# Diagonals to VectorE, fillers without a wait, low parts dealt out anew, in a state-space and mixture-of-experts block on eight cores

## The chip, the cores and the metric

The program runs on all 8 cores of one Trainium2 chip, cores 0 to 3 on one die and 4 to 7 on the other. Each core takes half of one batch entry (128 of 256 time steps as its own, with the steps before them where it needs them), and the cores exchange nothing. The metric is the device time in microseconds of the slowest core. An engine is named as in the profile: PE is TensorE, PEld its weight load, DVE is VectorE, ACT is ScalarE, POOL is GpSimd, SP is SyncE, which here issues every DMA.

## The reference

```
x = x + ssm(ctx, z=layernorm(x))      # 4 x 256 x 256, ctx 4 x 256 x 128
x = x + ffn(layernorm(x))
ssm:  u      = silu(conv4(in_proj @ ctx) + b)            # 256 channels
      dt, B, C = x_proj @ u                              # 8, 16, 16 rows
      delta  = softplus(dt_proj @ dt + bias)
      state[c,n] = state[c,n] * exp(delta * A[c,n]) + delta * u * B[n]   # a scan over time
      y      = (sum_n state * C[n] + D * u) * silu(z)
ffn:  a shared expert and 8 routed experts (top 2 by softmax), each
      silu(x @ gate) * (x @ up) @ down, H = 256, I = 512; every expert is
      computed for every token and weighted
```

All is f32. To be accurate, the products with routed weights use three terms: each weight matrix is split in a high part (rounded to the fast f32 format) and a low part (weight minus high part), and the activations likewise: high by high, low by high, high by low.

## The kernel before

**Set-up.** SP loads the parameters in two parts (`par`), the small matrices `dtw`, then x and the first weights. TensorE first runs fillers (`keep_warm`, L317 to L323): matmuls of a tile of ones whose results nobody reads. Then come the input projection (L328), the taps of the convolution on ScalarE and VectorE (L591, L790), tanh and u (L599, L795), and the products that give dt and B (`add_step`, L355). ScalarE makes b_t (B by time) and delta; `turn_u(k)` transposes u, `step_u(k)` on VectorE makes du_t = delta * u for one half k of the channels.

**Units.** The 256 channels x 16 states are 8 units (k, g): channel half k and group g of 4 states. For a unit, `drives(u)` on TensorE multiplies du_t by diagonal matrices diag_b that hold B, which turns them back to channels and scales them at once (8 matmuls, into one of two PSUM pairs, so it waits for scan u-2). The diagonals are made once for each group by `b_diagonals` on GpSimd (L720 to L726), and serve both channel halves. ScalarE makes the decays (L615, four exponentials, a ring of 3 buffers), VectorE runs the scan (L824, in halves at L847 for the first and the last unit), GpSimd multiplies by C (`parts`, L739), and `add_states(u)` on TensorE adds the four products by transposes into PSUM. A scan waits for the part of the unit three before it. C reaches GpSimd by way of DRAM: VectorE writes c_rows (L872), SP waits for it, sends it (`c_wire`) and loads it back to all partitions in four transfers (`c_all`, L299). SP's queue holds most weight loads behind these.

**Hand-over.** After unit 7 TensorE adds the last states, VectorE gates y and makes the new x (L841, L889), TensorE turns and centres it (`turn_x1`, `centre`), ScalarE copies it out (xc_t, L657). Two of ScalarE's high-part splits (L573) lie between the units, and three lie ahead of the copies. Five fillers stand in TensorE's queue after scan 6 (L444 to L446), two more ahead of the last states.

**Experts.** Step i (0 to 8, 0 is the shared expert) has gate and up products (`project`), and in step i TensorE also turns the hidden tile of step i-1 (`turn`) and does the down product of step i-2 (`down`). ScalarE does tanh, the high parts of weights and of the hidden tile. VectorE's queue in step i is: gated(i), hid(i), then a low part of a weight if DVE_LOWS has one for i (two copies to PSUM and two subtractions, L983 and L985), then hid_lo(i-1) (L991). GpSimd does all other low parts (L730), one after the other, from the end of the units on. The order of each engine is that of the program text; nothing is scheduled at run time but by semaphores. Two down matrices are loaded over diag_b and used whole (`PLAIN_DOWNS`).

Of the kernel before, what the change touches and what calls it, by code (L numbers as in the profile page):

```python
# [7 lines left out]
BF16 = mybir.dt.bfloat16  # L8
ALU = mybir.AluOpType
# [3 lines left out]
P = 128  # L13
# [11 lines left out]
I = 512  # L25
# [5 lines left out]
NG = 4  # L31
GROUPS = NS // NG
UNITS = [(k, g) for k in range(KH) for g in range(GROUPS)]
BLOCKS = WIN // P
# [33 lines left out]
PLAIN = {PLACE[i, DOWN]: n for n, i in enumerate(PLAIN_DOWNS)}  # L68
SPLITS = [n for n in range(MATS) if n not in WHOLE and n not in PLAIN]
TURN = {n: j for j, n in enumerate(SPLITS)}  # L70
DVE_LOWS = {2: PLACE[2, DOWN], 3: PLACE[5, UP], 4: PLACE[4, DOWN], 5: PLACE[7, UP], 6: PLACE[6, DOWN], 7: PLACE[7, DOWN]}
DVE_TURNS = [TURN[DVE_LOWS[i]] for i in sorted(DVE_LOWS)]
POOL_TURNS = [j for j in range(len(SPLITS)) if j not in DVE_TURNS]
FETCH = WHOLE + SPLITS[:RAW] + sorted(PLAIN) + SPLITS[RAW:]
# [34 lines left out]
def build(nc, xz, xo, params, dt_w, weights, c_wire, out):  # L109
    with ExitStack() as stack:  # L110
        def sb(name, shape, dt=F32):
            return stack.enter_context(nc.sbuf_tensor(name, shape, dt))

        def sem(name):
            return stack.enter_context(nc.semaphore(name))
# [20 lines left out]
        wg = par[:, C_WG:C_END].rearrange("p (k e) -> p k e", k=KH)  # L136


        filler = sb("filler", [P, I], BF16)
        eps = sb("eps", [P, 1])  # L140
        ones = sb("ones", [P, P])
        a_neg = sb("a_neg", [P, KH * NS])
# [93 lines left out]
        whole_in = [sem(f"whole_in{m}") for m in (GATE, UP)]  # L236
        out_stored = sem("out_stored")

        filler_set, dtw_zeroed, eps_set, ones_set, zeros_set = sem("filler_set"), sem("dtw_zeroed"), sem("eps_set"), sem("ones_set"), sem("zeros_set")
        b_cols_done, map_made, map_done = sem("b_cols_done"), sem("map_made"), sem("map_done")  # L240
        a_exp_done, a_neg_done = sem("a_exp_done"), sem("a_neg_done")
        d_half_done, diag_d_done = sem("d_half_done"), sem("diag_d_done")
# [3 lines left out]
        tanh_u_done, u_done = sem("tanh_u_done"), sem("u_done")  # L246
        xdbl_done, ut_done = sem("xdbl_done"), sem("ut_done")
        c_rows_done, c_copied = sem("c_rows_done"), sem("c_copied")
        b_t_done, half_diag_done, diag_b_done = sem("b_t_done"), sem("half_diag_done"), sem("diag_b_done")
        dtp_done, delta_done, du_done, turned_done = sem("dtp_done"), sem("delta_done"), sem("du_done"), sem("turned_done")  # L250
        half_decay_done, half_drive_done = sem("half_decay_done"), sem("half_drive_done")
        decay_done, drive_done, scan_done = sem("decay_done"), sem("drive_done"), sem("scan_done")
# [63 lines left out]
        def _(pe):  # L316
# [2 lines left out]
                for _ in range(count):  # L319
                    nc.tensor.matmul(bank_of[:, 0:cols], filler[:, 0:P], filler[:, 0:cols], start=True, stop=True)  # L320

            pe.wait_ge(filler_set, 1)
            keep_warm(7)  # L323


            pe.wait_ge(par_in, 16)
# [35 lines left out]
            add_step(0, 0)  # L362
            pe.wait_ge(u_done, KH)
            add_step(0, 1).then_inc(dtp_done, 1)
            turn_u(0)
            add_step(1, 0)
            add_step(1, 1).then_inc(dtp_done, 1)
            turn_u(1)
            pe.wait_ge(par2_in, 16)
            for k in range(KH):  # L370
# [11 lines left out]
            def drives(u):  # L382

                k, g = UNITS[u]
                pe.wait_ge(du_done, k + 1)
                if u >= 2:
                    pe.wait_ge(scan_done, u - 1)
                some = NG // 2
                for half in range(2):
                    pe.wait_ge(*((half_diag_done, 1) if u == 0 and half == 0 else (diag_b_done, g + 1)))  # L390
                    to = ps_drive[1 - u % 2][:, half * I:(half + 1) * I].rearrange("p (n b t) -> p n b t", n=some, b=BLOCKS)
                    first = g * NG + half * some
                    for b in range(BLOCKS):
                        mm = nc.tensor.matmul(to[:, :, b, :], du_t[:, k, b, :], diag_b[:, b, first:first + some, :],  # L394
                                              start=(b == 0), stop=True, skip_group_check=True)
                    if u == 0 and half == 0:
                        mm.then_inc(half_drive_done, 1)
                mm.then_inc(drive_done, 1)
# [29 lines left out]
            for u in range(len(UNITS)):  # L428
                if u + 2 < len(UNITS):
                    drives(u + 2)  # L430
                if 1 <= u <= GROUPS - 1 or u >= GROUPS + 2:
                    add_states(u - 1)
                if u == GROUPS + 1:
                    add_states(u - 2)
                    pe.wait_ge(decay_done, GROUPS)
                    skip(1)
                    pe.wait_ge(gate2_done, 1)
                    for t, of in enumerate((z, gate2)):
                        for k in range(KH):
                            mm = nc.tensor.matmul(ps_gt[:, k * P:(k + 1) * P], of[:, k, :], ident, start=(t == 0 and k == 0),  # L440
                                                  stop=(t == 1), is_transpose=True, skip_group_check=True)
                    mm.then_inc(gt_done, 1)
                    add_states(u - 1)
                if u == len(UNITS) - 2:  # L444
                    pe.wait_ge(scan_done, len(UNITS) - 1)
                    keep_warm(5)  # L446
            def turn_x1(k):

                nc.tensor.matmul(ps_xct[k][:, 0:P], xo_sb[:, k * P:(k + 1) * P], ident, start=True, stop=False, is_transpose=True,
# [117 lines left out]
        def _(act):  # L567
# [55 lines left out]
            for u, (k, g) in enumerate(UNITS):  # L623
                act.wait_ge(turned_done, k + 1)
                decays(u)
                for _ in range(HI_IN_UNIT[u]):
                    split_hi(split)
                    split += 1
                if u == 0:
                    act.wait_ge(eps_set, 1)  # L630
                    act.wait_ge(zmv_done, 1)
                    variance_log(slice(0, KH))
                    inverse_root(slice(0, KH), 1)
                if u == GROUPS - 1:
                    tables("exp_and_others")
                if u == GROUPS:
                    act.wait_ge(c_in[GROUPS - 1], 16)
                    nc.scalar.copy(ps_c, c_all[:, NS - NG // 2:, :].rearrange("p n t -> p (n t)")).then_inc(c_copied, 1)
                if u == GROUPS + 1:
                    act.wait_ge(shift_done, 1)  # L640
                    act.wait_ge(xz_in, 16)
                    for half in range(KH):
                        nc.scalar.activation(z[:, half, :], xz_sb[:, half, 0:OWN], ACT.Identity, bias=shift[:, half:half + 1],
                                             scale=root[:, half:half + 1]).then_inc(z_done, 1)
                    act.wait_ge(z_done, KH)
                    nc.scalar.activation(tanh_z[:, :, :], z[:, :, :], ACT.Tanh, scale=0.5).then_inc(tanh_z_done, 1)
# [41 lines left out]
        def _(pool):  # L688
# [67 lines left out]
            pool.wait_ge(b_t_done, 1)  # L756
            b_diagonals(0, NG // 2).then_inc(half_diag_done, 1)
            b_diagonals(NG // 2, NG // 2).then_inc(diag_b_done, 1)
            for g in range(1, GROUPS):
                b_diagonals(g * NG, NG).then_inc(diag_b_done, 1)  # L760
            parts(0)
            parts(1)
# [12 lines left out]
        def _(dve):  # L775
# [5 lines left out]
                ins.then_inc(chain, 1)  # L781
                dve.wait_ge(chain, links[chain.name])

            nc.vector.memset(filler[:, :], 1.0).then_inc(filler_set, 1)  # L784
            for k, j in TAP_ORDER:
                if j == 1:
                    dve.wait_ge(tap0_done, k + 1)
# [24 lines left out]
            def step_u(k):  # L812
                dve.wait_ge(ut_done, k + 1)
                dve.wait_ge(delta_done, k + 1)
                nc.vector.scalar_tensor_tensor(out=du_t[:, k, :, :], in0=ps_ut[k], scalar=0.5,
                                               in1=delta_t[:, k, :, :], op0=ALU.mult, op1=ALU.mult).then_inc(du_done, 1)

            def scan(u):

# [48 lines left out]
                half_scan(u, 1).then_inc(scan_done, 1)  # L868

            step_u(0)  # L870
            dve.wait_ge(xdbl_done, 1)
            nc.vector.tensor_scalar(c_rows[:, :], ps_xdbl[0:NS, 0:OWN], 0.5, None, ALU.mult).then_inc(c_rows_done, 1)  # L872
            step_u(1)
            dve.wait_ge(zeros_set, 1)
            early_scan()
            for u in range(1, len(UNITS) - 1):
# [176 lines left out]
```

## Time and profile before

| | us |
|---|---|
| median of 3 runs (lowest, highest) | 88.78 (86.85, 88.87) |
| profiled execution, its own time | 87.74 |
| its span on the slowest core, core 1 | 85.9 |
| spans of the other cores | 84.4 to 85.0 |
| busy on core 1: PE, DVE, ACT, POOL | 78.0, 63.9, 60.5, 62.5 |

The profile follows one execution on the slowest core. The span runs from the first to the last instruction; the execution's own time also holds what lies around it. An engine's busy time is the sum of its instructions; the idle time ahead of an instruction is given with what ended it. Ends of matmuls are modelled and overlap, so spacings are taken from start to start. In the chain of waits each step is followed back to what released it, so its pieces add up to the span.

### The profile page before, as it was taken

The numbers are of one execution on the slowest core, as the hardware profiler recorded it, in microseconds if no ns is written. First come the engines' busy times: TensorE is split into PE (matmuls) and PEld (weight loads), VectorE is DVE, ScalarE is ACT, GpSimd is POOL, SyncE is SP. The second block draws the span as 40 slices with busy tenths as digits, with TensorE's granted clock in tenths as the row PEclk, the third lists the DMA queues.
The fourth block names the chain that finished last, engine by engine and source line by source line (L and its number), as shares of the span: only waits on it lengthen the run. The fifth ranks groups of instructions, "written<-read, shape, count | busy, mean of one in ns | idle before, by whom it ended". The sixth has DMA issues, their size and how long they took to land.

```text
span 85.9 us, 1311 instructions; the slowest of 8 cores (84.4 to 85.9 us)
## 1 busy us (share of the span) xinstructions
PE 78.0 (91%) x420; PEld 62.5 (73%) x420; DVE 63.9 (74%) x113; ACT 60.5 (70%) x105; POOL 62.5 (73%) x55
## 2 busy tenths in 40 slices
PE   3999499598999899999999999999999999798870
PEld 1477287386888688765688988889797988677860
DVE  2019682869999999657887669997999939999630
ACT  5025759999999986999579989479893989332200
POOL 5000749999688959999999999999999696550000
PEclk9999999999999999999999999999999999999998
DMA  1698930398999995967768677848999930000001
GB/s 15 162 213 252 342 122 10 70 129 189 334 322 322 349 374 191 402 204 204 179 210 227 214 233 229 246 51 322 236 280 347 397 120 0 0 0 0 0 0 61
DMA packets 5366, 16.23 MB, mean 189 GB/s; under 512 B 600, under 2 KB 1256, under 8 KB 5360
## 3 DMA queue, kind: packets, MB, share of 16 engines
q1 hardware_dynamic: 5360, 16.16, 62.9%
q8 instruction: 3, 0.05, 0.2%
q14 instruction: 3, 0.02, 0.1%
HBM read 16.02 MB, written 0.14 MB: 188 GB/s over the span
## 4 chain that ended last, share of the span: by engine, by line
PE 66%; DVE 10%; DMA 8%; POOL 6%; issue 4%; ACT 3%; SPq 0%; DVEq 0%; ACTq 0%; POOLq 0%
PE drives L394 13%; PE bank L505 11%; PE drives L505 11%; DMA par<-params 8%; PE drives L548 7%; POOL diag_b L723 5%; PE bank L519 4%; PE bank L416 4%; PE drives L527 4%; DVE state L824 3%; PE drives L485 2%; PE bank L485 2%; PE drives L320 2%; PE bank L355 2%; DVE drives L983 2%
## 5 line engine op out<-in xcount | busy, mean ns | idle before, releaser
L730 POOL TENSOR_TENSOR w_lo<-w_raw,w_hi 128x1024 fp32r<-128x1024 f32 x17 | 40.1, 2391 | 2.3 <-ACT w_hi L573 2.3
L573 ACT CAST w_hi<-w_raw 128x1024 fp32r<-128x1024 f32 x23 | 23.7, 1054 | 0.1
L394 PE MATMUL drives<-diag_b,du_t 128*128 128x256 f32 x64 | 15.5, 384 | 1.5 <-POOL diag_b L723 0.9
L394 PEld LDWEIGHTS drives<-diag_b,du_t 128*128 128x128 f32 x64 | 11.4, 190 | 4.0 <-issue 2.6
L824 DVE TENSOR_TENSOR_SCAN state<-decay,drives 128x1024 f32<-128x1024 f32 x6 | 13.4, 2275 | 0.8 <-PE drives L394 0.8
L615 ACT ACTIVATE decay<-bank,a_neg 128x255 f32<-128x255 f32 x32 | 12.4, 494 | 0.0
L671 ACT ACTIVATE decay<-drives,half_scale 128x512 f32<-128x512 f32 x9 | 6.2, 691 | 7.6 <-PE drives L505 7.4
L983 DVE COPY drives<-w_hi 128x512 f32<-128x512 f32 x12 | 8.3, 693 | 3.5 <-ACT w_hi L573 3.3
L739 POOL TENSOR_TENSOR part<-state,c_all 128x512 f32<-128x512 f32 x7 | 8.9, 1275 | 1.9 <-issue 0.9
L723 POOL TENSOR_TENSOR diag_b<-par,b_t 128x512 f32<-128x512 f32 (+1 forms) x10 | 8.3, 869 | 1.1 <-ACT b_t L603 1.1
L985 DVE TENSOR_TENSOR w_lo<-w_raw,drives 128x512 fp32r<-128x512 f32 x12 | 8.3, 688 | 0.4
L585 ACT ACT_TABLE_LOAD x6 | 7.7, 1283 | 0.8 <-PEq L1045 0.7
L320 PE MATMUL drives<-filler 128*128 128x512 bf16 (+1 forms) x18 | 6.2, 468 | 1.6 <-DVE filler L784 1.4
L963 DVE SCALAR_TENSOR_TENSOR decay<-decay,drives 128x512 f32<-128x512 f32 x9 | 6.1, 681 | 1.4 <-ACT decay L671 1.4
L681 ACT CAST hid_hi<-bank 128x512 fp32r<-128x512 f32 x7 | 4.1, 588 | 4.2 <-PE bank L519 4.2
L972 DVE SCALAR_TENSOR_TENSOR state<-decay,wts,bank 128x512 f32<-128x512 f32 x9 | 6.7, 748 | 0.4
L790 DVE SCALAR_TENSOR_TENSOR conv<-drives,par,conv 128x256 f32<-128x256 f32 x6 | 2.6, 480 | 4.9 <-ACT conv L591 4.8
L519 PE MATMUL bank<-par,state 128*128 128x128 f32 x36 | 5.5, 273 | 0.6 <-DVE state L972 0.6
L505 PE MATMUL drives<-w_hi,xc_hi 128*128 128x512 f32 x16 | 5.9, 447 | 0.0
L519 PEld LDWEIGHTS bank<-par,state 128*128 128x128 f32 x36 | 4.4, 139 | 2.0 <-DVE state L972 0.8
L696 POOL TENSOR_SCALAR step_map<-par 128x32 f32<-128x32 f32 x1 | 0.3, 298 | 7.4 <-DMA par<-params 7.4
L847 DVE TENSOR_TENSOR_SCAN state<-decay,drives 128x512 f32<-128x512 f32 x4 | 4.7, 1208 | 1.3 <-ACT decay L615 1.3
(130 smaller groups left out, 146.1 us busy)
## 6 DMA issues: line engine op xcount, KB each, us to landing
w_raw<-weights SPq DMA_DIRECT2D x23, 512.0 KB, 8.2
w_whole<-weights SPq DMA_DIRECT2D x2, 512.0 KB, 8.5
c_all<-c_wire SPq DMA_DIRECT2D x4, 256.0 KB, 6.9
diag_b<-weights SPq DMA_DIRECT2D x2, 512.0 KB, 4.9
par<-params SPq DMA_DIRECT2D x1, 262.5 KB, 3.0
xz_sb<-xz SPq DMA_DIRECT2D x1, 256.0 KB, 7.3
xo_sb<-xo SPq DMA_DIRECT2D x1, 128.0 KB, 7.1
out<-result SPq DMA_DIRECT2D x1, 128.0 KB, 1.7
```

What stands on the lines that cost most here:

```text
L320: nc.tensor.matmul(bank_of[:, 0:cols], filler[:, 0:P], filler[:, 0:cols], start=True, stop=True)
L394: mm = nc.tensor.matmul(to[:, :, b, :], du_t[:, k, b, :], diag_b[:, b, first:first + some, :], start=(b == 0), stop=True, skip_group_check ...
L505: mm = nc.tensor.matmul(out_bank, x[:, k, :], w[s][:, k * I:(k + 1) * I], start=(t == 0), stop=(t == len(todo) - 1))
L519: mm = nc.tensor.transpose(ps_hid[i % 2][:, c * P:(c + 1) * P], hid[i % 2][:, c * P:(c + 1) * P], ident)
L573: nc.scalar.copy(w_hi[j % SPLIT][:, :], w_raw[j % RAW][:, :]).then_inc(w_hi_done, 1)
L615: ins = nc.scalar.activation(decay[u % RING][:, n, 1:], ps_delta[k][:, 1:WIN], ACT.Exp, scale=a_neg[:, c:c + 1])
L723: ins = nc.gpsimd.tensor_tensor(diag_b[:, b, first:first + some, :], ident.unsqueeze(1).to_broadcast([P, some, P]), b_t[:, b, first:first ...
L730: return nc.gpsimd.tensor_tensor(w_lo[j % SPLIT][:, :], w_raw[j % RAW][:, :], w_hi[j % SPLIT][:, :].bitcast(F32), ALU.subtract)
L739: nc.gpsimd.tensor_tensor(part[u % PARTS][:, :, :], state[u % RING][:, :, OWN:], c_all[:, g * NG:(g + 1) * NG, :], ALU.mult).then_inc(part ...
L824: nc.vector.tensor_tensor_scan(state[u % RING][:, :, :].rearrange("p n t -> p (n t)"), decay[u % RING][:, :, :].rearrange("p n t -> p (n t ...
L983: nc.vector.tensor_copy(ps_moved, w_hi[j % SPLIT][:, cols].bitcast(F32)).then_inc(hi_moved, 1)
L985: nc.vector.tensor_tensor(w_lo[j % SPLIT][:, cols], w_raw[j % RAW][:, cols], ps_moved, ALU.subtract).then_inc(dve_lo_done, 1)
```

## The change

- Group 1 of the diagonals is no longer made by GpSimd but by VectorE, in two instructions that read B straight from PSUM (`unit1_diagonals`), after both step_u and c_rows, ahead of the first scan. drives of group 1 wait for a semaphore of its own.
- step_u(1) goes ahead of c_rows on VectorE; turn_u(0) goes behind both add_step(1) on TensorE; the variance logarithm of ScalarE goes from unit 0 to unit 1.
- The fillers read a constant of the program's preamble, broadcast over the columns, in place of a tile that VectorE sets. The first ones are eight in place of seven, and wait for nothing.
- The five fillers after scan 6 are gone, with the wait ahead of them.
- VectorE has no low part in step 6. In step 7 it does that of down(6), which it did in step 6; that of down(7), which it did in step 7, goes to GpSimd.

```diff
 TURN = {n: j for j, n in enumerate(SPLITS)}
-DVE_LOWS = {2: PLACE[2, DOWN], 3: PLACE[5, UP], 4: PLACE[4, DOWN], 5: PLACE[7, UP], 6: PLACE[6, DOWN], 7: PLACE[7, DOWN]}
+DVE_LOWS = {2: PLACE[2, DOWN], 3: PLACE[5, UP], 4: PLACE[4, DOWN], 5: PLACE[7, UP], 7: PLACE[6, DOWN]}
 DVE_TURNS = [TURN[DVE_LOWS[i]] for i in sorted(DVE_LOWS)]
...
         wg = par[:, C_WG:C_END].rearrange("p (k e) -> p k e", k=KH)
-        filler = sb("filler", [P, I], BF16)
+        filler = nc.const_aps.tensor(1.0, [P, I], BF16)
         eps = sb("eps", [P, 1])
...
                     nc.tensor.matmul(bank_of[:, 0:cols], filler[:, 0:P], filler[:, 0:cols], start=True, stop=True)
-            pe.wait_ge(filler_set, 1)
-            keep_warm(7)
+            keep_warm(8)
             pe.wait_ge(par_in, 16)
...
             add_step(0, 1).then_inc(dtp_done, 1)
-            turn_u(0)
             add_step(1, 0)
             add_step(1, 1).then_inc(dtp_done, 1)
+            turn_u(0)
             turn_u(1)
...
                 for half in range(2):
-                    pe.wait_ge(*((half_diag_done, 1) if u == 0 and half == 0 else (diag_b_done, g + 1)))
+                    if g == 1:
+                        pe.wait_ge(unit1_diag_done, BLOCKS)
+                    elif u == 0 and half == 0:
+                        pe.wait_ge(half_diag_done, 1)
+                    else:
+                        pe.wait_ge(diag_b_done, max(g, 1))
                     to = ps_drive[1 - u % 2][:, half * I:(half + 1) * I].rearrange("p (n b t) -> p n b t", n=some, b=BLOCKS)
...
                     add_states(u - 1)
-                if u == len(UNITS) - 2:
-                    pe.wait_ge(scan_done, len(UNITS) - 1)
-                    keep_warm(5)
             def turn_x1(k):
...
                     split += 1
-                if u == 0:
+                if u == 1:
                     act.wait_ge(eps_set, 1)
...
             b_diagonals(NG // 2, NG // 2).then_inc(diag_b_done, 1)
-            for g in range(1, GROUPS):
+            for g in range(2, GROUPS):
                 b_diagonals(g * NG, NG).then_inc(diag_b_done, 1)
...
                 dve.wait_ge(chain, links[chain.name])
-            nc.vector.memset(filler[:, :], 1.0).then_inc(filler_set, 1)
             for k, j in TAP_ORDER:
...
                                                in1=delta_t[:, k, :, :], op0=ALU.mult, op1=ALU.mult).then_inc(du_done, 1)
+            def unit1_diagonals():
+
+                some = slice(NG, 2 * NG)
+                dve.wait_ge(b_t_done, 1)
+                dve.wait_ge(delta_done, 1)
+                dve.wait_ge(par2_in, 16)
+                for b in range(BLOCKS):
+                    nc.vector.scalar_tensor_tensor(out=diag_b[:, b, some, :], in0=ps_bt[:, b, some].unsqueeze(2).to_broadcast([P, NG, P]),
+                                                   scalar=1.0 if b else live, in1=ident.unsqueeze(1).to_broadcast([P, NG, P]),
+                                                   op0=ALU.mult, op1=ALU.mult).then_inc(unit1_diag_done, 1)
+
             def scan(u):
...
             step_u(0)
+            step_u(1)
             dve.wait_ge(xdbl_done, 1)
             nc.vector.tensor_scalar(c_rows[:, :], ps_xdbl[0:NS, 0:OWN], 0.5, None, ALU.mult).then_inc(c_rows_done, 1)
-            step_u(1)
+            unit1_diagonals()
             dve.wait_ge(zeros_set, 1)
...
```

## Rows read from the trace of the kernel before

**Rows 1.** Spans by core: us, mean granted TensorE clock.
```profile
core 1: 85.9 us, clock 0.997
...
core 3: 85.0 us, clock 1.000
```
**Rows 2.** The chain that ended last, share of the span by engine.
```profile
PE 66%; DVE 10%; DMA 8%; POOL 6%; issue 4%; ACT 3%; SPq 0%; DVEq 0%; ACTq 0%; POOLq 0%
```
**Rows 3.** The chain in order of time, core 1: start us, us, what.
```profile
1.89 7.16 DMA par<-params
...
12.08 4.33 POOL diag_b L723 x6
...
16.54 1.98 PE drives L394 x8
...
33.76 1.08 PE drives L320 x5
34.84 0.44 PE bank L416 x4
```
**Rows 4.** Timeline, core 1, set-up: start, us, instruction, [idle before, releaser].
```profile
0.72 1.28 ACT L585 ACT_TABLE_LOAD   x1 [0.72 <-PEq L1045]
...
1.44 3.17 PE L320 MATMUL drives<-filler 128*128 128x512 bf16 x7 [1.44 <-DVE filler L784]
...
4.40 1.93 PE L328 MATMUL drives<-par 128*128 128x259 f32 x4
...
13.70 1.89 PE L394 MATMUL drives<-diag_b,du_t 128*128 128x256 f32 x8
13.74 0.40 DVE L815 SCALAR_TENSOR_TENSOR du_t<-bank,delta_t 128x256 f32<-128x256 f32 x1
...
15.44 2.33 DVE L847 TENSOR_TENSOR_SCAN state<-decay,drives 128x512 f32<-128x512 f32 x2 [1.30 <-ACT decay L615]
```
**Rows 5.** Timeline, core 0, the same projection.
```profile
4.40 1.05 PE L328 MATMUL drives<-par 128*128 128x259 f32 x4
```
**Rows 6.** Costliest groups of the page: busy, mean ns of one, idle before.
```profile
L963 DVE SCALAR_TENSOR_TENSOR decay<-decay,drives 128x512 f32<-128x512 f32 x9 | 6.1, 681 | 1.4 <-ACT decay L671 1.4
```
**Rows 7.** Timelines of VectorE, ScalarE and GpSimd, core 1, units.
```profile
18.54 13.36 DVE L824 TENSOR_TENSOR_SCAN state<-decay,drives 128x1024 f32<-128x1024 f32 x6 [0.77 <-PE drives L394]
...
23.09 1.57 ACT L615 ACTIVATE decay<-bank,a_neg 128x255 f32<-128x255 f32 x4
...
27.55 1.55 ACT L615 ACTIVATE decay<-bank,a_neg 128x255 f32<-128x255 f32 x4
...
22.47 1.28 POOL L739 TENSOR_TENSOR part<-state,c_all 128x512 f32<-128x512 f32 x1 [0.84 <-DMA c_all<-c_wire]
```
**Rows 8.** Timeline of ScalarE, core 1, hand-over.
```profile
34.62 2.94 ACT L573 CAST w_hi<-w_raw 128x1024 fp32r<-128x1024 f32 x3
37.47 0.66 ACT L657 COPY xc_t<-drives 128x128 f32<-128x128 f32 x2
```
**Rows 9.** Timelines of TensorE, VectorE and GpSimd, core 1, last steps.
```profile
67.41 0.72 PE L548 MATMUL drives<-w_hi,hid_hi 128*128 128x256 f32 x4
...
68.90 0.62 PE L505 MATMUL drives<-w_hi,xc_hi 128*128 128x512 f32 x2
...
72.05 0.72 PE L548 MATMUL drives<-w_hi,hid_hi 128*128 128x256 f32 x4
...
74.32 0.39 PE L505 MATMUL drives<-w_hi,xc_hi 128*128 128x512 f32 x1
...
77.47 0.72 PE L548 MATMUL drives<-w_hi,hid_hi 128*128 128x256 f32 x4
...
79.87 0.66 PE L519 MATMUL bank<-par,state 128*128 128x128 f32 x4 [0.64 <-DVE state L972]
...
70.21 0.69 DVE L983 COPY drives<-w_hi 128x512 f32<-128x512 f32 x1 [1.53 <-ACT w_hi L573]
...
73.94 2.40 POOL L730 TENSOR_TENSOR w_lo<-w_raw,w_hi 128x1024 fp32r<-128x1024 f32 x1 [1.60 <-ACT w_hi L573]
```

More of the change, by code:

```diff
@@ L237, in build @@
         out_stored = sem("out_stored")
-        filler_set, dtw_zeroed, eps_set, ones_set, zeros_set = sem("filler_set"), sem("dtw_zeroed"), sem("eps_set"), sem("ones_set"), sem("zeros_set")
+        dtw_zeroed, eps_set, ones_set, zeros_set = sem("dtw_zeroed"), sem("eps_set"), sem("ones_set"), sem("zeros_set")
         b_cols_done, map_made, map_done = sem("b_cols_done"), sem("map_made"), sem("map_done")
@@ L248, in build @@
         c_rows_done, c_copied = sem("c_rows_done"), sem("c_copied")
-        b_t_done, half_diag_done, diag_b_done = sem("b_t_done"), sem("half_diag_done"), sem("diag_b_done")
+        b_t_done, half_diag_done, diag_b_done, unit1_diag_done = sem("b_t_done"), sem("half_diag_done"), sem("diag_b_done"), sem("unit1_diag_done")
         dtp_done, delta_done, du_done, turned_done = sem("dtp_done"), sem("delta_done"), sem("du_done"), sem("turned_done")
```

## The prediction

> **What bounds the kernel now.** I read the spans by core first: core 1 is the slowest at 85.9 us, core 3 stands at 85.0 [rows 1]. The profiled execution took 87.74 us, so 1.84 us lie around the span; it is 1.04 us below the median of the runs shown (88.78) and inside their 86.85 to 88.87. Then the chain of waits: TensorE carries 66% of it [rows 2], so what can be gained lies where TensorE isn't what is waited for. The chain in order of time shows four such places. In the set-up the second part of the parameters lands only at 9.05 us on this core (1.89 + 7.16), and GpSimd works on diagonals from 12.08 for 4.33 us before the drives of unit 1 run at 16.54. At the hand-over to the experts five filler matmuls take 1.08 us [rows 3]. In the tail TensorE waits twice for VectorE, which comes below. The experts between, from 38 to 72 us, are TensorE back to back, and the change touches nothing in them.
>
> **First fillers.** They waited for a memset of VectorE until 1.44; ScalarE, whose first instruction waits for nothing, started at 0.72, and I let TensorE do the same. Seven fillers took from 1.44 to 4.40 [rows 4], 0.42 each; eight from 0.72 end at about 4.1, 0.3 earlier. Where the parameters are in by then, the projection starts 0.3 earlier, and the array may be at full pace sooner: core 0 did the four projection matmuls in 1.05 us [rows 5], core 1 in 1.93 [rows 4]. But on core 1 none of that reaches the chain: ScalarE's exponential of a_log waits for the parameters until 9.05, and tanh is queued behind it. I take 0. Ends: 0 here, 0.3 + 0.88 = 1.2 for the head of a core that has its parameters early; and on the other side, if a filler that reads the constant were twice as long (0.42 more, eight times), the projection would start 3 us late. Nothing speaks for that, and it is left to the slow cases. The removed memset (0.5 us or so of an idle VectorE) has no other reader.
>
> **turn_u(0) behind add_step(1), step_u(1) ahead of c_rows.** A group of four transposes holds the chain for 0.44 us [rows 3], so the two that move let delta(1), the table load and all decays start 0.22 earlier. du(0) comes some 0.35 later, covered by the turn of delta that precedes drives(0) at 13.70. step_u(1) (0.40, before at 13.74) [rows 4] fills time in which VectorE waited for c_rows' input, so c_rows keeps its place; so do, behind it on SP's queue, c_wire, the four c_all transfers and the weight loads.
>
> **Diagonals of group 1 on VectorE.** No such instruction is in the trace. The nearest is the 128x512 scalar_tensor_tensor with one PSUM operand, 681 ns [rows 6]; the other end is GpSimd's rate for the same product, 4.33 us for four halves and two wholes [rows 3], 1.08 a whole. I take 0.68, as engine and form are the same: 1.36 for two. VectorE was idle for 1.30 ahead of its half scans at 15.44 [rows 4], and step_u(1) out of the way frees 0.3 more: the diagonals run from about 13.8 to 15.15. The half scans could start at 15.22, 0.22 earlier with their decays, so they are just covered; at 1.08 each they would start at 15.95, and the front would gain 0.2 in all. GpSimd has two instructions less, so groups 2 and 3 come 2 us earlier.
>
> **What the scans gain.** drives(0) end at 15.59 (13.70 + 1.89) [rows 4], drives(1) follow at once and end near 17.4, and scan 0, two halves of 2.33 together from 15.22, ends at 17.55. Scan 1 starts there and not at 18.54 [rows 7]: 0.95 to be had. Then something else is late. Scans run every 13.36 / 6 = 2.227 us [rows 7], so scan 4 started at 25.22 and scan 6 at 29.67; their decays ended at 24.66 and 29.10 [rows 7]. That is slack of 0.56 and 0.57, plus the 0.22: 0.78. (The variance logarithm moves from unit 0 to unit 1, ahead of both, and changes no sum.) GpSimd's second part waited for c_all until 22.47 and takes 1.28 [rows 7]; it is done at 23.75, and scan 4 needs it at 24.27 at the earliest: enough on this core, by half a microsecond. I take **0.75** out of 0 to 0.95.
>
> **The five fillers.** Without them TensorE is up to 1.08 earlier [rows 3], but not alone: ScalarE copies xc_t at 37.47, straight behind three splits from 34.62 (2.94 us) [rows 8] that hang on the gate's transposes, and these on the last drives. ScalarE therefore moves by the scans' 0.75 and no more. The fillers count **0**, covered by the three splits; 1.08 more if that cover were gone. The price is a gap of about 0.9 us in TensorE's work ahead of the shared expert.
>
> **Low parts.** A down product takes 1.49 us from its first matmul to the next projection when nothing is late (67.41 to 68.90). That of expert 5 took 2.27 (72.05 to 74.32), as hid_lo(5) stood in VectorE's queue behind a low part that waited 1.53 for its high part and began at 70.21. With step 6 empty hid_lo(5) runs near 68.7: 0.78 back. That of expert 6 took 2.40 to the next transposes (77.47 to 79.87), since hid(8) was behind a low part too: 0.91 back, if VectorE keeps up [rows 9]. In the old clock: tanh(7) and up(7) are ready by 72, the low part of 6 takes four passes of 0.7 from 72.7 to 75.6, then hid_lo(6), gated(8) and hid(8) end at 77.6, and TensorE asks at 78.2. GpSimd gets the low part of down(7). It had idled 1.60 before its last one, and one takes 2.40 [rows 9]: the last ends 0.8 later, near 77.1, and is wanted past 80. No load waits for either. Together **1.69**; the lower end is the one idle time of 0.64 before expert 8's transposes [rows 9].
>
> Sum: 0 + 0.75 + 0 + 1.69 = 2.44; a span of 85.9 - 2.44 = 83.5 and a time of **85.3 us**. Core 3, at 85.0 with the same tail and a front gain of 0.5 or more, ends near 82.8, so core 1 still ends last.
>
> **The clock in that gap.** On core 1 TensorE still ran the projection at 0.48 us a matmul from 4.40 to 6.33, its lower level, after fillers from 1.44; core 0 had 0.26 from 4.40 on [rows 4, 5]. So getting back takes 3.0 to 4.9 us, and a fall costs half of that, 1.5 to 2.5. Against a fall stand the drives at 16.54: they follow a wait of nearly a microsecond and take 1.98 for eight [rows 3], as drives(0) did (1.89) [rows 4]. I count 0. The Trainium skill (TensorE: Matmul & The Clock Gate, Part 1) says that the slow clock is the default and activity releases it; if this gap were enough by that rule, the sum would come out at 86.8 to 87.8. It is a rival, priced from the rows above.
>
> **Rivals.**
> - *The clock falls at the hand-over.* For: five matmuls fewer, a gap where none was. Against: the drives at 16.54. 85.3 + 1.5 to 2.5 gives 86.8 to 87.8. It makes the kernel slower than before once the low level lasts over 4.9 us (half is 2.44); a second fall in the head would pass 89.5. 10%, half of it slower than before by over 2%.
> - *The scans gain nothing*: c_all and the parts, a decay, or a slow read of PSUM takes the place of the diagonals. For: GpSimd waited for c_all at 22.47 [rows 7]. Against: half a microsecond of slack. 87.74 - 1.69 = 86.05. 13%.
> - *Only the first stall of the tail goes*, as the low part of 6 at step 7 still holds up hid(8). For: 0.6 of slack is little. Against: two queue entries fewer ahead of it. 85.3 + 0.91 = 86.2. 12%.
> - *No core has its parameters late and the head gains too*: 85.0 - 0.3 - 0.5 - 1.69 = 82.5, or 84.3 us. For: core 3. 15%.
> - That the fillers don't begin earlier after all changes nothing on core 1, so it is no case of its own.
> - The forecast: 50%.
>
> **Numbers.** The range reaches down to the head case with a little of the scans' 0.95 (84.0) and up over the two cases with a lost gain, the median's distance from the profiled run (85.3 + 1.04 = 86.3) and the cheap end of the clock case: 87.0. About 2%, here 1.75 us, is what a measurement tells from no change. Nine tenths of the forecast lie beyond it, all of the head case, and a third of the two cases with a lost gain (1.69 and 1.53 us): 0.45 + 0.15 + 0.08 = 0.68 faster, 0.05 slower, 0.27 within.
>
> **What would show it.** drives(0) and drives(1) touch, and unit 0's scans are followed by unit 1's with no wait; a decay releases scan 4 or 6 after a short idle time; xc_t still comes straight behind the third split; TensorE has no idle time in the down products of 5 and 6; the last low part ends near 76. Wrong would be: expert matmuls of 512 columns at double the spacing after the hand-over, a scan that waits for GpSimd by more than 0.3 us, idle time before expert 8's transposes, or a low part of GpSimd that TensorE waits for.

## The result, and the profile after

The changed kernel takes 84.88 us (median of 4; 84.5 in the profiled execution), against 88.14 (median of 4) before; the ratio is 0.9734, 95% interval 0.9674 to 0.9794. An execution in which cores of one die run at a lower clock takes longer (89.3 us, one of the four of the changed kernel) and is left out of the ratios, and the two of 88.8 and 88.9 before are at that level. So a third of the 3.3 us between the two medians is not the change: beside the experiments below, the kernel before has a median of 87.0 twice, and of 87.4 the third time (87.0 without its two longest). What the change gives is 2.1 to 2.3 us. Likewise, of the 3.24 us between the two profiled executions, about 0.85 is the late transfer of the parameters that core 1 had before and no core had after.

The spans of the changed kernel by core (us, mean granted clock), fastest and slowest:

```profile
core 2: 81.4 us, clock 1.000
...
core 4: 82.7 us, clock 1.000
```

On the page of core 4, the chain's shares by engine, the scans, GpSimd's parts and its low parts (busy us, mean ns | idle before, releaser):

```profile
PE 65%; POOL 12%; ACT 9%; issue 7%; DVE 4%; POOLq 0%; ACTq 0%
...
L731 POOL TENSOR_TENSOR w_lo<-w_raw,w_hi 128x1024 fp32r<-128x1024 f32 x18 | 42.5, 2397 | 0.3 <-ACT w_hi L574 0.3
...
L835 DVE TENSOR_TENSOR_SCAN state<-decay,drives 128x1024 f32<-128x1024 f32 x6 | 13.6, 2282 | 1.0 <-POOL part L740 0.8
...
L740 POOL TENSOR_TENSOR part<-state,c_all 128x512 f32<-128x512 f32 x7 | 8.8, 1276 | 4.4 <-DMA c_all<-c_wire 3.8
```

TensorE's share hardly moved ([rows 2] had 66%), but GpSimd's doubled (6% before), and it is no longer there for the diagonals alone: it stands in the chain with the parts, which waited 3.8 us for c_all. The chain in order of time (start, us, what):

```profile
0.76 3.57 PE drives L320 x8
...
10.78 5.51 POOL diag_b L724 x8
16.29 2.62 issue
...
18.95 1.28 POOL part L740
20.23 1.91 issue
...
22.18 1.26 POOL part L740
...
33.17 2.94 ACT w_hi L574 x3
36.11 0.17 ACT xc_t L658
36.28 0.14 issue
36.41 1.10 PE drives L486 x2
```

The two pieces called issue, 2.62 and 1.91, are GpSimd on its way to a part: in its timeline it waits 1.85 and 1.95 us there for c_all, and the rest of the first piece is still the diagonals, which are in the chain only as what came ahead on its queue. Later the three splits and the copy of xc_t follow, and behind 36.41 the chain is TensorE up to the last addition: neither wait of the tail is left. The units on core 4, all engines (start, us, instruction [idle before, releaser]):

```profile
12.39 3.62 PE L398 MATMUL drives<-diag_b,du_t 128*128 128x256 f32 x16
12.43 1.33 DVE L825 SCALAR_TENSOR_TENSOR diag_b<-bank,par 128x512 f32<-128x512 f32 x2
...
13.91 2.33 DVE L858 TENSOR_TENSOR_SCAN state<-decay,drives 128x512 f32<-128x512 f32 x2
...
16.16 6.71 DVE L835 TENSOR_TENSOR_SCAN state<-decay,drives 128x1024 f32<-128x1024 f32 x3
...
22.18 1.26 POOL L740 TENSOR_TENSOR part<-state,c_all 128x512 f32<-128x512 f32 x1 [1.95 <-DMA c_all<-c_wire]
...
23.47 2.29 DVE L835 TENSOR_TENSOR_SCAN state<-decay,drives 128x1024 f32<-128x1024 f32 x1 [0.61 <-POOL part L740]
...
25.98 2.29 DVE L835 TENSOR_TENSOR_SCAN state<-decay,drives 128x1024 f32<-128x1024 f32 x1 [0.23 <-POOL part L740]
...
28.48 2.29 DVE L835 TENSOR_TENSOR_SCAN state<-decay,drives 128x1024 f32<-128x1024 f32 x1 [0.21 <-PE drives L398]
```

The reader is to see two things. The diagonals do what they were meant to: two instructions in 1.33 us, just done when the half scans start, drives(0) and drives(1) as one run of 16, scan 1 straight behind scan 0 where [rows 7] had 0.77 of idle time. And from scan 4 on it is given back: scan 4 (23.47) waits 0.61 for the part of unit 1, scan 5 waits 0.23 for the next part, which is late behind it, and scan 6 waits 0.21 for its drives, which stand in TensorE's queue behind the product of that part. That is 1.05 us in three waits. On core 0, whose c_all landed earlier, scan 4 waits for its decay instead, and scans 5 and 6 for nothing:

```profile
22.75 6.73 DVE L835 TENSOR_TENSOR_SCAN state<-decay,drives 128x1024 f32<-128x1024 f32 x3 [0.38 <-ACT decay L616]
```

The tail, TensorE and GpSimd on core 4, which answer to [rows 9]:

```profile
70.60 0.72 PE L549 MATMUL drives<-w_hi,hid_hi 128*128 128x256 f32 x4
...
72.09 0.62 PE L506 MATMUL drives<-w_hi,xc_hi 128*128 128x512 f32 x2
...
75.24 0.72 PE L549 MATMUL drives<-w_hi,hid_hi 128*128 128x256 f32 x4
...
76.73 0.60 PE L520 MATMUL bank<-par,state 128*128 128x128 f32 x4
...
66.11 9.52 POOL L731 TENSOR_TENSOR w_lo<-w_raw,w_hi 128x1024 fp32r<-128x1024 f32 x4 [0.30 <-ACT w_hi L574]
```

Both down products take 1.49 us now (72.09 - 70.60, 76.73 - 75.24), where they took 2.27 and 2.40. From the shared expert's first matmul to the end of the span it is 82.7 - 36.41 = 46.3 us; before it was 85.9 - 37.87 = 48.0 on core 1.

The stage ahead of the experts is best read as a distance that no core's luck with the parameters enters: from the first product of u (the step products, L355 before) to the shared expert's first matmul. Worked out from the timelines of every core:

```
                     core 0      1      2      3      4      5      6      7   us
before                27.49  27.66  27.48  27.49  27.48  27.48  27.48  27.47
changed               26.77  26.99  26.78  26.77  27.33  26.77  26.86  26.76
changed, after_again  27.48  27.12  26.77  26.76  26.91  27.53  26.90  27.63
diag_undone           27.49  27.49  27.50  27.48  27.49  27.49  27.48  27.49
c_first               26.76  26.80  26.75  26.80  26.75  26.80  26.76  26.77
```

### The profile page after: what moved, and what is told of

The parts are those of the page before. It is cut to its first block, busy times and chain, and to the rows that moved or that the text cites. A ratio compares the mean times of both kernels' runs of the same rounds, so it can differ in the third digit from the quotient of the medians.

```text
span 82.7 us, 1300 instructions; the slowest of 8 cores (81.4 to 82.7 us)
## 1 busy us (share of the span) xinstructions
PE 76.7 (93%) x416; PEld 61.4 (74%) x416; DVE 61.6 (74%) x110; ACT 60.2 (73%) x105; POOL 62.4 (75%) x54
## 3 DMA queue, kind: packets, MB, share of 16 engines
q1 hardware_dynamic: 5360, 16.16, 65.5%
## 4 chain that ended last, share of the span: by engine, by line
PE 65%; POOL 12%; ACT 9%; issue 7%; DVE 4%; POOLq 0%; ACTq 0%
PE bank L506 14%; PE drives L506 13%; PE drives L549 12%; POOL diag_b L724 7%; PE bank L520 5%; POOL part L740 5%; PE drives L398 4%; PE drives L320 4%; PE drives L528 4%; ACT w_hi L574 4%; DVE conv L790 3%; ACT L586 3%; PE drives L486 2%; PE bank L486 2%; PE bank L420 1%
## 5 line engine op out<-in xcount | busy, mean ns | idle before, releaser
L731 POOL TENSOR_TENSOR w_lo<-w_raw,w_hi 128x1024 fp32r<-128x1024 f32 x18 | 42.5, 2397 | 0.3 <-ACT w_hi L574 0.3
L724 POOL TENSOR_TENSOR diag_b<-par,b_t 128x256 f32<-128x256 f32 (+1 forms) x8 | 6.3, 826 | 2.9 <-ACT b_t L604 2.9
L995 DVE COPY drives<-w_hi 128x512 f32<-128x512 f32 x10 | 6.9, 692 | 2.0 <-ACT w_hi L574 1.8
L997 DVE TENSOR_TENSOR w_lo<-w_raw,drives 128x512 fp32r<-128x512 f32 x10 | 6.9, 687 | 0.3
L320 PE MATMUL drives<-const-bfloat16-1.0 128*128 128x512 bf16 (+1 forms) x14 | 5.4, 510 | 1.3 <-PEq L1057 0.8
L420 PE MATMUL bank<-par,part 128*128 128x128 f32 x32 | 5.0, 279 | 0.9 <-POOL part L740 0.8
L1003 DVE TENSOR_TENSOR hid_lo<-bank,hid_hi 128x512 fp32r<-128x512 f32 x7 | 4.8, 685 | 1.3 <-ACT hid_hi L682 1.2
L420 PEld LDWEIGHTS bank<-par,part 128*128 128x128 f32 x32 | 3.6, 140 | 2.6 <-POOL part L740 2.1
```

What stands on the lines that cost most here:

```text
L420: mm = nc.tensor.matmul(ps_y[k][:, 0:P], part[u % PARTS][:, n, :], ident, start=False, stop=(g == GROUPS - 1 and n == NG - 1), is_transpos ...
L724: ins = nc.gpsimd.tensor_tensor(diag_b[:, b, first:first + some, :], ident.unsqueeze(1).to_broadcast([P, some, P]), b_t[:, b, first:first ...
L731: return nc.gpsimd.tensor_tensor(w_lo[j % SPLIT][:, :], w_raw[j % RAW][:, :], w_hi[j % SPLIT][:, :].bitcast(F32), ALU.subtract)
```

## The experiments

**after_again**: the changed kernel once more, beside the last three experiments.

> The changed kernel itself, on the chip and beside the runs of before that the next three kernels have. All theories: 84.9 us, 0.974 of before.

Measured: 84.95 us, ratio 0.9758 (0.9703 to 0.9813), an interval that reaches past 0.98 where the first one did not. Its cores are the third line of the table.

The theory after the first trace of the changed kernel: the low parts give 1.7 us; the diagonals give 0.7 on a core whose c_all lands early and next to nothing on one where it lands late, and the slowest core is one of the latter; the five fillers were covered; the first fillers give 0.3. Rivals are in each expectation. Where nothing else is said, an experiment starts from the changed kernel.

**low_undone**: the low parts dealt out as before.

```diff
-DVE_LOWS = {2: ..., 5: PLACE[7, UP], 7: PLACE[6, DOWN]}
+DVE_LOWS = {2: ..., 5: PLACE[7, UP], 6: PLACE[6, DOWN], 7: PLACE[7, DOWN]}
```

> The changed kernel with the low parts dealt out as before (VectorE has one in step 6 and one in step 7 again, GpSimd 17 in all). My theory: the two waits of the tail come back and cost 1.7 us (0.78 + 0.91), so this is 86.6 us where the changed kernel has 84.9, and from the shared expert's first matmul to the end it takes 48.0 us again and not 46.3. Rival, that part of the tail's gain came from elsewhere (an earlier start, fewer instructions on VectorE): at most 1.0 us slower than the changed kernel, 85.9 or less.

Measured: 86.62 us (7 runs), 1.74 above the changed kernel's 84.88; ratio to before 0.9944 (0.9923 to 0.9966). Both waits are back, here on core 7:

```profile
72.62 0.74 PE L549 MATMUL drives<-w_hi,hid_lo 128*128 128x256 f32 x4 [0.50 <-DVE hid_lo L1003]
...
78.75 0.66 PE L520 MATMUL bank<-par,state 128*128 128x128 f32 x4 [0.64 <-DVE state L984]
```

Before, core 1 had 0.51 at the first of these places and 0.64 at the second [rows 9]. From the shared expert's first matmul to the end it takes 48.0 to 48.2 us on every core, as before. Everything else in the change together is worth the remaining 0.3 to 0.7 us (the interval of the ratio, on 87.0).

**diag_undone**: the diagonals of group 1 on GpSimd, c_rows ahead of step_u(1).

```diff
-                    if g == 1:
-                        pe.wait_ge(unit1_diag_done, BLOCKS)
-                    elif u == 0 and half == 0:
+                    if u == 0 and half == 0:
...
-                        pe.wait_ge(diag_b_done, max(g, 1))
+                        pe.wait_ge(diag_b_done, g + 1)
...
-            for g in range(2, GROUPS):
+            for g in range(1, GROUPS):
...
-            step_u(1)
             dve.wait_ge(xdbl_done, 1)
...
-            unit1_diagonals()
+            step_u(1)
```

> The changed kernel with the diagonals of group 1 on GpSimd and c_rows ahead of step_u(1), as before; the other moves stay. My theory: scan 1 comes about 1.0 us later on every core, but the slowest core loses less, because on a core whose c_all lands late the scans were held up by the parts anyway: 0.2 to 0.7 us slower than the changed kernel, 85.1 to 85.6. Rival A, the prediction as it stands (0.75 on the slowest core, with no loss to c_all): 85.6 to 85.8. Rival B, c_all takes it all: within 0.1 of the changed kernel's 84.9.

Measured: 84.86 us, ratio 0.9759 (0.9721 to 0.9797). That is rival B, or the low end of mine: 0.0 by the medians, 0.2 by the ratios. VectorE, TensorE and again VectorE on core 5:

```profile
13.91 2.33 DVE L856 TENSOR_TENSOR_SCAN state<-decay,drives 128x512 f32<-128x512 f32 x2 [1.07 <-ACT decay L614]
15.23 1.96 PE L396 MATMUL drives<-diag_b,du_t 128*128 128x256 f32 x8 [0.95 <-POOL diag_b L722]
...
17.23 2.29 DVE L833 TENSOR_TENSOR_SCAN state<-decay,drives 128x1024 f32<-128x1024 f32 x1 [1.00 <-PE drives L396]
```

Scan 1 comes 1.1 us later (17.23 against 16.16 on a core with the same 9.07 of head), as expected, and yet the time is the same. The table says why: all cores are at 27.48 to 27.50, the worst cores of the changed kernel at 27.33 to 27.63. The diagonals speed up the cores that don't end last.

**five_back**: the five fillers after scan 6.

```diff
+                if u == len(UNITS) - 2:
+                    pe.wait_ge(scan_done, len(UNITS) - 1)
+                    keep_warm(5)
```

> The changed kernel with the five fillers after scan 6 back. My theory: they are covered by ScalarE's three splits ahead of the xc_t copies; TensorE has 0.9 us of idle time in two pieces there now, so 1.08 us of fillers cost 0 to 0.2 us: 84.9 to 85.1. Rival, they were on the path: 0.7 to 1.1 us slower, 85.6 to 86.0. Rival, the clock gains by them: expert matmuls of 512 columns would be slower without them; both are at 0.22 us spacing by my theory.

Measured: 84.85 us, ratio 0.9743 (0.9708 to 0.9777): nothing, as the prediction had it. From the shared expert's first matmul to the end its core 0 takes 83.3 - 37.01 = 46.3 us, as the kernel without the fillers does, so the clock gains nothing by them either. Its 28.0 us up to there (37.01 - 8.97) is the longest of any core of these runs and not the fillers' doing: its scans waited 0.35, 0.89 and 0.23 us for parts, and from the start of its last scan to the expert it takes 5.72 us (37.01 - 31.29), where core 4 of the changed kernel takes 5.73 (36.41 - 30.68).

**head_undone**: the tile of ones, its memset, and seven first fillers behind them.

```diff
-        filler = nc.const_aps.tensor(1.0, [P, I], BF16)
+        filler = sb("filler", [P, I], BF16)
...
-            keep_warm(8)
+            pe.wait_ge(filler_set, 1)
+            keep_warm(7)
...
+            nc.vector.memset(filler[:, :], 1.0).then_inc(filler_set, 1)
```

> The changed kernel with the tile of ones, VectorE's memset and seven first fillers that wait for it, as before. My theory: the projection starts at 4.40 again instead of 4.12, and step_map's products 0.3 us later on each core, with more on a core where the clock rises later: 0.3 us slower on average, 85.2, and 0 on a core whose second part of the parameters is late. Rival, the clock's rise sooner is what counts: over 0.5 us slower, 85.4 or more. Rival, nothing: the parameters' transfer sets the time on the slowest core, 84.9.

Measured: 85.21 us, ratio 0.9779 (0.9728 to 0.983): 0.33 slower by the medians, with intervals that overlap. In the trace the products of u start at 9.35 on the cores with the slow projection and not at 9.07, which is the 0.28 by which the projection itself is later (4.40, 4.12). With 1.74, 0.0 to 0.2, 0 and 0.33 the parts add up to 2.1 to 2.3, the whole; the last of them is the least certain as a time, and rests on the 0.28 of the trace.

**c_first**: SP holds back seven weight loads until the second c_all transfer has landed.

```diff
                         sp.dma_start(c_all[:, some, :], ...).then_inc(c_in[g], 16)
+                    sp.wait_ge(c_in[1], 16)
```

> The changed kernel with one wait more on SP: the seven weight loads that stand behind the c_all transfers are issued only when the second c_all transfer has landed. My theory: the wait that took the place of the diagonals is c_all, slowed by those loads; held back, they let the first c_all land 3 us after its issue and the second 4, no scan waits for GpSimd's parts on any core, scan 4 waits 0.4 for its decay on all, and the shared expert starts 26.8 us after the products of u on each core where it was 26.8 to 27.3: 0.4 us faster than the changed kernel, 84.4, with a smaller spread of cores. Rival A, the weights then come too late for the splits ahead of the experts: slower than 85.2, with ScalarE idle before a split. Rival B, c_all is slow by itself (its 512-byte rows to 128 partitions) and not by the loads: landing times unchanged, 84.9 to 85.5.

Measured: 84.16 us (84.1 to 84.18), ratio 0.9677 (0.9662 to 0.9691), 0.5 to 0.7 us faster than the changed kernel and steadier than any other. GpSimd's first two parts on the slowest core, core 1, where its scan 4 waits 0.40 for a decay:

```profile
17.64 1.27 POOL L741 TENSOR_TENSOR part<-state,c_all 128x512 f32<-128x512 f32 x1 [0.55 <-DMA c_all<-c_wire]
20.26 1.27 POOL L741 TENSOR_TENSOR part<-state,c_all 128x512 f32<-128x512 f32 x1 [1.35 <-DMA c_all<-c_wire]
```

The second part can start at 20.26, and on core 4 of the changed kernel at 22.18. My 3 and 4 us to landing were too short for this core (the first transfer was issued at 13.92 and its part starts 3.7 us later; for the second it is nearly 6 us), yet it is soon enough: every core is at 26.75 to 26.80 in the table. The time from issue to landing of the slowest of the four transfers is 4.1 to 6.5 us over the eight cores, and 5.0 to 8.2 in the changed kernel. So the loads behind c_all are what made it too late for scan 4; they are not all of its time.

**diag_undone_c_first**: both edits.

> The changed kernel with its weight loads held back until the second c_all transfer has landed, and the diagonals of group 1 on GpSimd again. It says what the diagonals are worth where c_all isn't late. My theory: 0.7 us, what is left of the 0.95 when scan 4 waits for its decay: this kernel is at 84.85 where the held-back one is at 84.16. Rival, the diagonals are worth nothing even then: 84.2. The unheld pair showed 0.0 to 0.2.

Measured: 84.87 us against 84.16, all cores at 27.47 to 27.49 from the products of u to the expert. So the diagonals are worth 0.7 us where c_all isn't late (0.8 by the ratios), the term of the prediction (0.75), and holding the loads back is worth nothing without them (84.87, 84.86). Each move alone gives 0 to 0.2; together 0.7.

**hi4**: two splits of ScalarE ahead of the xc_t copies.

```diff
-HI_FIRST = 5
+HI_FIRST = 4
```

> The changed kernel with two splits of ScalarE ahead of the xc_t copies and not three (HI_FIRST 4; the third comes in step 0 of the experts). My theory: these splits are what holds the hand-over, so the copies follow TensorE's transposes at once, the 0.6 us of idle time ahead of the shared expert goes, and the kernel is 0.5 to 0.6 us faster, 84.3, unless the extra 1.0 us of ScalarE in the experts' first steps is waited for. Rival A, it is: no gain, with TensorE idle before a product of step 1 or 2. Rival B, the transposes or the statistics of x hold the hand-over: within 0.1 of 84.9.

Measured: 84.09 us (83.69 to 84.88), ratio 0.9645 (0.9622 to 0.9667): 0.8 us, where I had 0.5 to 0.6. ScalarE on core 1:

```profile
32.63 2.00 ACT L574 CAST w_hi<-w_raw 128x1024 fp32r<-128x1024 f32 x2
...
34.53 0.27 ACT L658 COPY xc_t<-drives 128x128 f32<-128x128 f32 x1
...
35.08 0.27 ACT L658 COPY xc_t<-drives 128x128 f32<-128x128 f32 x1 [0.29 <-PE drives L455]
```

The first copy still comes right behind the splits, and only the second one waits for TensorE. On cores with an early c_all the stage is 25.85 us, 0.92 less than 26.77. I had taken it that the shared expert needs all of TensorE's centring behind it, but its first matmul needs the first copy only. The profiled execution is the slowest of the five (84.88) for a reason of its own, in the waits of its slowest core, core 7 (total us, times, longest):

```profile
ACT w_hi L574 <- DMA w_raw<-weights: 3.6, 3, 2.2
```

On that core weights came late in the experts: 83.1 - 35.17 = 47.9 us there against 46.3 or 46.4 on the other seven. That this split order makes it more frequent is neither shown nor ruled out.

**hi4_five**: the five fillers with two splits.

> The same with two splits ahead of the copies, and the five fillers back as well. My theory: with the cover gone the fillers are on the path; of their 1.08 us, 0.3 fall into idle time that TensorE has before the last turn of x, so 0.6 to 0.9 us slower than the same kernel without them, 85.0 to 85.2. Rival, TensorE had them hidden behind GpSimd's or VectorE's last parts: as fast as without them. This tells whether their removal was worth nothing or only covered.

Measured: 84.57 us, ratio 0.9721 (0.9706 to 0.9737), 0.5 to 0.7 us slower than hi4. TensorE and ScalarE on core 5:

```profile
32.29 1.25 PE L320 MATMUL drives<-const-bfloat16-1.0 128*128 128x512 bf16 x5
...
36.01 0.27 ACT L661 COPY xc_t<-drives 128x128 f32<-128x128 f32 x1 [0.70 <-PE drives L458]
```

Now ScalarE waits 0.70 for TensorE. On cores with an early c_all the stage takes 26.63 to 26.74 us, 0.8 to 0.9 more than in hi4. So the same five matmuls cost nothing behind three splits and 0.5 to 0.7 by the times behind two: their removal was covered, not worthless.

**no_first**: no first filler at all, one execution.

```diff
-            keep_warm(8)
```

> The changed kernel without any first filler: TensorE begins with the projection when the parameters are in. My theory: the projection starts at about 3.8 and not 4.1, but at 0.43 to 0.48 us a matmul, and so do the products of the set-up up to about 7 us; the head is 0.5 to 1.0 us longer and the time 85.4 to 86.0. Rival, the fillers buy nothing as the head waits for transfers and VectorE's taps: 84.6 to 85.0.

Measured: 84.74 us, so by the time it is the rival. The trace is less plain. TensorE and ScalarE on core 6, the last to end:

```profile
3.85 2.09 PE L326 MATMUL drives<-par 128*128 128x259 f32 x4 [3.85 <-DMA par<-params]
5.18 0.56 ACT L591 ACTIVATE conv<-drives,par 128x256 f32<-128x256 f32 x1 [3.18 <-PE drives L326]
...
7.44 1.92 PE L336 MATMUL bank<-dtw,ones 128*128 128x128 f32 x8
```

The projection takes 2.09 us for its four matmuls on every core, twice the 1.04 of the quickest cores with fillers, and near the 1.93 of core 1 in [rows 4]. The profile gives a granted clock of 1.00 for these stretches, so that this is the lower of the clock's two levels (1.2 and 2.4 GHz) is read from the doubled time and not from that figure. It starts when the parameters are in, 3.3 to 3.9 us on the eight cores, where the fillers hold it until 4.12 on most. ScalarE gets its input at 5.18, and at 5.30 on core 4 of the changed kernel. But what follows is slow too (the eight small products of `dtw` at 7.44 take 1.92, and 1.05 on core 4 of the changed kernel), and the products of u start at 8.5 to 10.0, 9.11 on average, against 8.3 to 9.1 and 8.76. So the head is longer, by 0.35 us on average and 0.9 on the slowest core, as half of my theory said. The time doesn't show it here because on core 6, with 9.98, no scan waited for a part (26.65 from there to the expert), while in the changed kernel the last core is one of a late c_all (9.08 and 27.33). One execution can't say what the fillers are worth in time.

**c_first_hi4** and **c_first_hi3**: held-back loads with two splits; and the same with the split of unit 3 moved into the experts too.

```diff
-HI_IN_UNIT = [0, 0, 0, 1, 0, 0, 1, 0]
-HI_FIRST = 5
+HI_IN_UNIT = [0, 0, 0, 0, 0, 0, 1, 0]
+HI_FIRST = 3
```

> Held-back weight loads and two splits ahead of the xc_t copies together. My theory: the two gains lie in different stages and add up (0.5 to 0.7 and 0.8): 83.4 us, 0.959 of before. Rival, the loads held back are late for ScalarE's splits in step 0 and 1: no better than 84.1.

> Held-back weight loads, no split in unit 3 and HI_FIRST 3, so still two splits ahead of the copies, and one ScalarE split less ahead of decay 4. My theory: the wait of scan 4 for its decay (0.4 us on each core) goes and the scans run back to back: 0.2 to 0.4 us below c_first_hi4, 83.1, unless the two splits that now fall into step 0 are waited for. Rival: they are, TensorE idles in the second or third step of the experts: 83.4 or more.

Measured: 83.43 us, ratio 0.9588 (0.9533 to 0.9644), and 82.96 us, ratio 0.9546 (0.948 to 0.9611). The first is the sum expected; the second move gives 0.4 to 0.5 more, where I had 0.2 to 0.4. In it six scans run without a gap, here on core 5:

```profile
16.31 13.37 DVE L836 TENSOR_TENSOR_SCAN state<-decay,drives 128x1024 f32<-128x1024 f32 x6
```

It is 2.0 us below the changed one beside which it ran, 4.0 below the 87.0 of before.

## Why the prediction was right, and where it was not

The forecast was 85.3 us in 84.0 to 87.0, 2.44 us below the profiled execution; measured are 84.88 and 2.1 to 2.3 us. The total held while two of its steps were off in opposite ways, and one of the signs it had named for being wrong, a scan that waits for GpSimd by more than 0.3 us, is there: 0.61 at scan 4 of core 4.

- **Low parts, 1.69.** Right: 1.74 us when undone. hid(8) on VectorE ended at 76.0 (75.25 + 0.75), as early as worked out: 77.6 less the 1.46 by which the experts start earlier is 76.1. GpSimd's last low part ended at 75.6 (66.11 + 9.52), which is my 77.1 less the same 1.46.
- **Diagonals and scans, 0.75.** The mechanism was right up to scan 1: 1.33 us on VectorE for my 1.36, and half scans 0.2 earlier. To be had were 1.1 us (diag_undone), not 0.95; my own figures, 18.54 - 17.55, give 0.99. The decay of scan 4 takes 0.38 of it back, where my slack of 0.78 left 0.17. So 0.7 is what the move gives where c_all is early. On the slowest core it gave 0.0 to 0.2. The step that failed is the sentence on c_all: "enough on this core, by half a microsecond". It was read from core 1, which was 0.85 us behind the others for want of its parameters, while its c_all landed about when the others' did. So it had slack that the others did not have, and the trace of before shows that, on core 4 for one:

```profile
17.52 13.36 DVE L824 TENSOR_TENSOR_SCAN state<-decay,drives 128x1024 f32<-128x1024 f32 x6 [0.78 <-PE drives L394]
...
22.07 1.27 POOL L739 TENSOR_TENSOR part<-state,c_all 128x512 f32<-128x512 f32 x1 [1.03 <-DMA c_all<-c_wire]
```

  Its scan 4 starts at 17.52 + 3 x 2.227 = 24.20, and 0.95 earlier is 23.25; the part that it needs ends at 23.34. There was no slack at all. I named this as a rival (13%, 86.05); its mechanism is what happened on the last cores. Its price was too high, as it started from an execution 0.7 us above an ordinary one and held no gain for the head.
- **First fillers, 0.** Mis-sized for the same reason. The head was pinned by the parameters on core 1 alone (10.21 to the products of u); in the other traces with first fillers no core has them later than 9.4, and the step is worth 0.3 us (head_undone). This was my rival with parameters that are nowhere late (15%, 84.3), and it came true together with the other one. The 0.3 that the projection starts earlier was right. That a core may be at full pace sooner is not what gives it: the projection still takes 1.72 us on core 4.
- **The five fillers, 0.** Right, with the cover that I named: the three splits (five_back, hi4, hi4_five).
- **The clock in the gap, no fall.** Right. The gap ahead of the shared expert is 0.60 us long on core 4, the first two matmuls behind it take 1.10 us as they did on core 1 before, and the stage from there takes 46.3 us, the 48.0 of before less the tail's gain. The granted clock is 1.000 over the span. The Trainium skill (TensorE: Matmul & The Clock Gate, Part 1) says that the slow clock is the default and that activity releases it; after a gap this short the trace shows no loss.
- **Who ends last.** Core 1 was to, with 83.5; it was core 4 with 82.7, a core of the late c_all, and 82.8 was what I had given for such cores.

So the right number is in part luck: 0.6 too much for the scans, 0.3 too little for the head, and a starting point 0.7 us above an ordinary run. Together they leave 85.3 + 0.6 - 0.3 - 0.7 = 84.9, so that errors of 1.6 us show as one of 0.4.

## What to carry to other kernels

A gain at the start of a pipeline is worth what the next supplier leaves of it: before counting it, compare every later input's arrival with its new due time, on each core and not only on the slowest one. The slowest core of one execution may be slow by an accident, and its slack is then an accident too. Work that is removed behind a longer piece on another engine gives nothing by itself, but it can be cashed in by shortening that piece (0 us behind three splits, 0.5 to 0.7 behind two); two moves that each give nothing can give 0.7 together, so a pair is worth trying before either is dropped.

## What the runs showed of the hardware

- Four broadcast transfers (c_all, 256 KB each) take 4.9 to 8.2 us from issue to landing on core 4 of the changed kernel, where seven loads of 512 KB are issued right behind them by the same engine. With these held back until the second has landed, they take 3.7 to 6.2 on core 1 of c_first. These are the slowest cores of their runs, with products of u that start at 9.08 on both; GpSimd can begin its second part at 20.26 in c_first, and at 22.18 in the changed kernel.
- A filler that reads one constant broadcast over 512 columns takes the same 0.42 us at the start as one that reads a tile: eight in 3.57 us here, seven in 3.17 [rows 4].
- The same product of ident and a broadcast column costs VectorE 0.67 us for 128x512 with the column read from PSUM (1.33 for two), GpSimd 1.08 by the chain [rows 3], and 1.02 in its timeline (2.04 for two on core 4 before).
- Without any first filler the projection takes twice as long (2.09 us for four, 1.04 on the quickest cores with fillers), but starts 0.3 to 0.8 us sooner on most cores; the products of u are 0.35 us later on average, in one execution.
